# Expert units taken in rounds over all eight experts, with slots and weights on chip

## The diff under test

The 40 units are taken in five rounds: unit j of every expert, then unit j + 1 of every expert. The slots of all experts (x_all, meta_all) and all weights (w1_all, w2_all) have places of their own on chip, with x_all and the output buffers sharing cells with tiles of other stages. The weights are loaded in three transfers during the first stage. A unit's slots come by two transfers, one of 64 numbers and one of the last two numbers of each row, straight into the form that PE reads; the copies into x_flat, meta and b1_in are gone. There are twelve output buffers in place of five, and a unit waits for the buffer of the unit twelve before it. POOL reads all eight counts ahead, sends the first pair of tiles of the first twelve units always, and no longer opens the buffers with five empty scatters. PE, POOL and DVE run the 40 units as straight code; ACT keeps a loop for the middle rounds.

```diff
+RING = 12
...
-    k, local = k + local // (2 * NU), local % (2 * NU)
-    return k, local, 2 * NU * k + local, 2 * k + local // NU, local // NU, local % NU, local % 2
+    j, e = k + local // E, local % E
+    return j, e, E * j + e, e % 2
...
-        w1_in = [sb(f"w1_in{i}", [P, F]) for i in range(2)]
-        w2_in = [sb(f"w2_in{i}", [P, 2, C]) for i in range(2)]
+        w1_all = sb("w1_all", [P, E, F])
+        w2_all = sb("w2_all", [P, E, 2, C])
...
+        x_all = sb("x_all", [P, E, ST, C])
+        x_cells = x_all[:].rearrange("p e s c -> p (e s c)")
+        meta_all = sb("meta_all", [P, E, ST, 2])
+        empty_row = x_cells[:, E * ST * C - ST * ROW:].rearrange("p (s c) -> p s c", c=ROW)
...
+        ys_all = sb("ys_all", [P, RING, UT, C])
+        cf_diag = ys_all[0:C, 0:4, :, :].rearrange("p b i c -> p (b i) c")
...
-        slot_in = [sb(f"slot_in{i}", [P, ST, ROW]) for i in range(2)]
-        x_flat = [sb(f"x_flat{i}", [P, ST * C]) for i in range(2)]
-        meta = [sb(f"meta{i}", [P, ST, 2]) for i in range(2)]
...
-        ys = [sb(f"ys{i}", [P, UT, C]) for i in range(NU)]
+        ys = [ys_all[:, b, :, :] for b in range(RING)]
...
-        def each_pair(engine, body):
+        def each_round(engine, body):
             body(0, False)
-            with engine.Fori(1, E // 2 - 1) as k:
-                body(k, False)
-            body(E // 2 - 1, True)
-        FIRST, OTHERS = slice(0, UT), slice(UT, ST)
+            with engine.Fori(1, NU - 1) as j:
+                body(j, False)
+            body(NU - 1, True)
...
-            def load_slots(k, u):
-                sp.dma_start(slot_in[u][:], slot_rows[bass.ds((2 * k + u) * CAP, CAP), :]
-                             .rearrange("(j p) c -> p j c", p=P)).then_inc(slot_loaded[u], 16)
-            def load_weights(k, u):
-                e = 2 * k + u
-                for a in range(2):
-                    sp.dma_start(w1_in[u][a * C:(a + 1) * C, :], w1[bass.ds(e, 1), :, :]
-                                 .rearrange("a d f -> (a d) f")).then_inc(w_loaded[u], 16)
-                sp.dma_start(w2_in[u][:], w2[bass.ds(e, 1), :, :]
-                             .rearrange("a (h f) c -> f (a h) c", h=2)).then_inc(w_loaded[u], 16)
-            for u in range(2):
-                load_weights(0, u)
+            for a in range(2):
+                sp.dma_start(w1_all[a * C:(a + 1) * C, :, :], w1.rearrange("e d f -> d e f")).then_inc(w_loaded, 16)
+            sp.dma_start(w2_all[:].rearrange("f e h c -> f (e h) c"),
+                         w2.rearrange("e (h f) c -> f (e h) c", h=2)).then_inc(w_loaded, 16)
             for u in range(2):
                 sp.wait_ge(rows_out[u], NG // 2 * S * 16)
-            first = slot_rows[0:CAP, :].rearrange("(j p) c -> p j c", p=P)
-            sp.dma_start(slot_in[0][:, 0:UT, :], first[:, 0:UT, :]).then_inc(first_slots, 16)
-            sp.dma_start(slot_in[0][:, UT:, :], first[:, UT:, :]).then_inc(slot_loaded[0], 16)
-            load_slots(0, 1)
-            with sp.Fori(0, E // 2 - 1) as k:
-                for u in range(2):
-                    sp.wait_ge(x_flat_done, 2 * k + u + 1)
-                    sp.wait_ge(meta_done, 2 * k + u + 1)
-                    load_slots(k + 1, u)
-                    sp.wait_ge(step_mm, y_made((2 * k + u + 1) * NU - 1))
-                    load_weights(k + 1, u)
+            def load_slots(j, e):
+                at = e * CAP + j * UT * P
+                here = slot_rows[at:at + UT * P, :].rearrange("(i p) c -> p i c", p=P)
+                sp.dma_start(x_all[:, e, UT * j:UT * (j + 1), :], here[:, :, 0:C]).then_inc(slot_loaded[e], 16)
+                sp.dma_start(meta_all[:, e, UT * j:UT * (j + 1), :], here[:, :, C:]).then_inc(meta_loaded[e], 16)
+            for j in range(NU):
+                for e in range(E):
+                    wait_past(sp, slot_loaded[e], 16 * j)
+                    wait_past(sp, meta_loaded[e], 16 * j)
+                    load_slots(j, e)
...
-            sent = [pool.alloc_register(f"sent{b}") for b in range(NU)]
-            pool.wait_ge(nowhere_set, 1)
-            for b in range(NU):
-                pool.indirect_dma_start(
-                    out=token_out, out_offset=bass.IndirectOffsetOnAxis(ap=nowhere[:], axis=0),
-                    in_=zero_row[:, 0, :], in_offset=None, bounds_check=last_token, oob_is_err=False).then_inc(y_out[b], 16)
-                pool.reg_mov(sent[b], 16)
-            def landed(b):
+            held = [pool.value_load(counts_held[0:1, e:e + 1], min_val=0, max_val=NTOK) for e in range(E)]
+            sent = [pool.alloc_register(f"sent{b}") for b in range(RING)]
+            for b in range(RING):
+                pool.reg_mov(sent[b], 0)
+            def landed(n):
+                b = n % RING
                 pool.wait_ge(y_out[b], sent[b])
                 pool.sem_inc(y_free, 1)
-            def pair(k, last):
-                for local in range(2 * NU):
-                    u, b = local // NU, local % NU
-                    if b == 0:
-                        held = pool.value_load(counts_held[0:1, bass.ds(2 * k + u, 1)], min_val=0, max_val=NTOK)
-                    pool.wait_ge(y_done, 2 * NU * k + local + 1)
-                    start(scattering)
-                    ids = meta[u][:].bitcast(u32)
-                    def scatter(tiles):
-                        for i in tiles:
-                            pool.indirect_dma_start(
-                                out=token_out, out_offset=bass.IndirectOffsetOnAxis(ap=ids[:, UT * b + i, 1:2], axis=0),
-                                in_=ys[b][:, i, :], in_offset=None,
-                                bounds_check=last_token, oob_is_err=False).then_inc(y_out[b], 16)
-                        pool.reg_add(sent[b], sent[b], 16 * len(tiles))
-                    for tiles in ((0, 1), (2, 3)):
-                        if b == 0 and tiles[0] == 0:
+            def send(j, e):
+                n = E * j + e
+                b = n % RING
+                ids = meta_all[:, e, UT * j:UT * (j + 1), :].bitcast(u32)
+                pool.wait_ge(y_done, n + 1)
+                start(scattering)
+                def scatter(tiles):
+                    for i in tiles:
+                        pool.indirect_dma_start(
+                            out=token_out, out_offset=bass.IndirectOffsetOnAxis(ap=ids[:, i, 1:2], axis=0),
+                            in_=ys[b][:, i, :], in_offset=None,
+                            bounds_check=last_token, oob_is_err=False).then_inc(y_out[b], 16)
+                    pool.reg_add(sent[b], sent[b], 16 * len(tiles))
+                for tiles in ((0, 1), (2, 3)):
+                    if n < RING and tiles[0] == 0:
+                        scatter(tiles)
+                    else:
+                        with pool.If(held[e] > P * (UT * j + tiles[0])):
                             scatter(tiles)
-                        else:
-                            with pool.If(held > P * (UT * b + tiles[0])):
-                                scatter(tiles)
-                    if not (isinstance(k, int) and k == 0 and local < LAG):
-                        landed((b - LAG) % NU)
-            each_pair(pool, pair)
-            for n in range(LAG):
-                landed((NU - LAG + n) % NU)
+                if n >= LAG:
+                    landed(n - LAG)
+            for j in range(NU):
+                for e in range(E):
+                    send(j, e)
+            for n in range(E * NU - LAG, E * NU):
+                landed(n)
...
-            def flatten(k, u, cols=slice(0, ST)):
-                if cols.stop == UT:
-                    act.wait_ge(first_slots, 16)
-                else:
-                    act.wait_ge(slot_loaded[u], 16 * (k + 1))
-                if not (isinstance(k, int) and k == 0):
-                    act.wait_ge(step_mm, slots_turned((2 * k + u - 1) * NU - 1))
-                nc.scalar.copy(x_flat[u][:, C * cols.start:C * cols.stop].rearrange("p (j c) -> p j c", c=C),
-                               slot_in[u][:, cols, 0:C]).then_inc(x_first_flat if cols.stop == UT else x_flat_done, 1)
...
-                    nk, nu = (k, 1) if local < NU else (k + 1, 0)
-                    at = 1 if isinstance(k, int) and k == 0 and local < NU else 0
-                    if local % NU == at and not (last and local >= NU):
-                        flatten(nk, nu)
-            each_pair(act, pair)
+            each_round(act, round_of)
...
-            def note(k, u):
-                e = 2 * k + u
-                dve.wait_ge(slot_loaded[u], 16 * (k + 1))
-                wait_past(dve, y_free, (e - 1) * NU)
-                nc.vector.tensor_copy(meta[u][:], slot_in[u][:, :, C:C + 2]).then_inc(meta_done, 1)
-            def bias_ahead(k, u):
-                nc.vector.tensor_copy(b1_in[u][:], b1_cols[:, bass.ds((2 * k + u) * 2, 2)]).then_inc(b1_done, 1)
-            def scaled(k, local, st):
```

(129 more changed lines are left out.)

5 lines of the change are left out of this document (1 added, 4 removed).

## What the kernel has to compute

```python
x = x + conv_ref(ln_over_channels(x), W, b)      # x: 16 x 64 x 32 x 32, fp32
t = to_tokens(x)                                 # 16384 tokens of 64 channels
h = ln(t); probs = softmax(h @ gate_w + gate_b)  # 8 experts, one (the best) for each token
idx = argmax(probs); prb = max(probs)
pos = rank of the token among those of its expert
kept = pos < 2560                                # ceil(1.25 * 16384 / 8); later tokens get no expert
buf[idx, pos] = h
y = relu(buf @ w1[e] + b1[e]) @ w2[e] + b2[e]    # 64 -> 256 -> 64
t = t + nan_to_num(y[idx, pos] * prb * kept, posinf=1e4, neginf=-1e4)
out = from_tokens(t)
```

## Where the time went without the edit

| | us |
|---|---|
| median of three runs (lowest to highest) | 473.29 (471.14 to 477.65) |
| profiled execution, its own time | 477.85 |
| profiled execution, span | 476.1 |
| busy in the span: PE / DVE / ACT / POOL | 274.7 / 249.3 / 152.8 / 228.1 |
| POOL busy with scatters into slot_rows (128) | 127.1 |
| POOL busy with scatters into token_out (94) | 93.9 |
| mean granted TensorE clock, share of full speed | 0.688 |

### Profiler output for the unedited kernel

One profiled execution on the slowest core, in us unless ns is written; L12 is line 12 of the kernel. 1 busy time (PEld: TensorE's weight loads), 2 busy tenths in 40 slices (PEclk: granted clock), 3 DMA queues, 4 the chain that ended last, 5 costly groups with the idle time before them and its releaser, 6 DMA issues.

```text
span 476.1 us, 5284 instructions
## 1 busy us (share of the span) xinstructions
PE 274.7 (58%) x1503; PEld 190.8 (40%) x1503; DVE 249.3 (52%) x691; ACT 152.8 (32%) x275; POOL 228.1 (48%) x235
## 2 busy tenths in 40 slices
PE   7697264474646755340067997638296282659461
PEld 5566253463545644240024554314153141335151
DVE  5787491765758574651004575606275052347843
ACT  3364233051523323030015555405163042336200
POOL 0106757066573747476763240665417564742300
PEclk9577566575556566565569897956689675759877
DMA  7991202003000000000063133013031030100099
GB/s 237 412 411 60 71 15 71 6 19 98 9 14 6 15 8 16 10 15 12 14 119 68 27 70 74 26 38 72 21 76 41 22 75 14 41 15 6 10 334 371
DMA packets 39096, 36.16 MB, mean 76 GB/s; under 512 B 29035, under 2 KB 31660, under 8 KB 39074
## 3 DMA queue, kind: packets, MB, share of 16 engines
q1 hardware_dynamic: 29474, 25.71, 17.7%
q0 software_dynamic: 7264, 5.87, 4.5%
q10 hardware_dynamic: 2336, 4.33, 2.4%
HBM read 16.23 MB, written 21.36 MB: 79 GB/s over the span
## 4 chain that ended last, share of the span: by engine, by line
another core or an unknown queue 21%; DVE 19%; PE 18%; issue 16%; ACT 12%; POOL 6%; DMA 5%; SPq 1%; ACTq 0%; POOLq 0%; DVEq 0%
PE psD L1208 8%; ACT hid L654 7%; POOL slot_rows L487 6%; DVE squares L766 3%; DMA x_flat<-token_out 2%; PE psX L1195 2%; PE psC L1195 2%; PE psC L1057 2%; DVE rows L863 1%; DVE mix L889 1%; DMA pix<-in_x_dram 1%; DVE mix L884 1%; DVE xn L817 1%; PE psM L1090 1%
## 5 line engine op out<-in xcount | busy, mean ns | idle before, releaser
L487 POOL DMA_INDIRECT slot_rows<-rows,slots x128 | 127.1, 993 | 97.5 <-DVE slots L918 59.2
L523 POOL DMA_INDIRECT token_out<-ys,meta x94 | 93.9, 999 | 105.0 <-DVE ys L997 80.0
L977 DVE TENSOR_TENSOR with_b<-psD,b_all 128x256 f32<-128x256 f32 x40 | 17.0, 424 | 97.5 <-remote 62.7
L1208 PE MATMUL psD<-hid,w_in 128*64 128x256 f32 x320 | 54.3, 470 | 8.8 <-ACT hid L654 7.0
L664 ACT COPY yT<-psD 128x256 f32<-128x256 f32 x40 | 15.0, 374 | 114.0 <-remote 69.7
L1218 PE MATMUL psD<-kc,yT 128*128 128x128 f32 x80 | 18.8, 323 | 53.4 <-ACT yT L664 38.5
L1208 PEld LDWEIGHTS psD<-hid,w_in 128*64 128x64 f32 x320 | 23.3, 164 | 28.8 <-ACT hid L654 13.2
L1218 PEld LDWEIGHTS psD<-kc,yT 128*128 128x128 f32 x80 | 10.9, 162 | 57.5 <-ACT yT L664 40.9
L766 DVE TENSOR_REDUCE squares<-sq 128x16 f32<-128x1024 f32 x16 | 19.4, 1215 | 27.0 <-issue 15.3
L1136 PE MATMUL psD<-kc,x1T 128*128 128x128 f32 x128 | 28.0, 407 | 7.1 <-ACT x1T L600 7.1
L1136 PEld LDWEIGHTS psD<-kc,x1T 128*128 128x128 f32 x128 | 26.0, 310 | 9.9 <-ACT x1T L600 6.2
(11 more groups left out here) (175 smaller groups left out, 537.4 us busy)
## 6 DMA issues: line engine op xcount, KB each, us to landing
slot_rows<-empty_row SPq DMA_DIRECT2D x8, 660.0 KB, 8.1
slot_in<-slot_rows SPq DMA_DIRECT2D x7, 660.0 KB
x_in<-in_x_dram SPq DMA_DIRECT2D x8, 512.0 KB
token_out<-zero_row SPq DMA_DIRECT2D x8, 512.0 KB, 11.0
slot_rows<-rows,slots POOLq DMA_INDIRECT x128
w_in<-in_L_ffn_w_dram SPq DMA_DIRECT2D x24, 64.0 KB
token_out<-ys,meta POOLq DMA_INDIRECT x94
x_in<-token_out SPq DMA_DIRECT2D x2, 512.0 KB, 3.9
```

What stands on the lines that cost most here:

```text
L487: pool.indirect_dma_start(out=slot_rows, out_offset=bass.IndirectOffsetOnAxis(ap=slots[G.u][:, s:s + 1], axis=0), in_=rows[G.u][:, s, :], ...
L523: pool.indirect_dma_start(out=token_out, out_offset=bass.IndirectOffsetOnAxis(ap=ids[:, UT * b + i, 1:2], axis=0), in_=ys[b][:, i, :], in_ ...
L977: nc.vector.tensor_tensor(with_b2[:], psD[:, 512 * w + 2 * P:512 * w + 2 * P + UT * C].rearrange("p (i c) -> p i c", c=C), b2_all[:, bass. ...
L1208: last = nc.tensor.matmul(psD[a * C:(a + 1) * C, 512 * w:512 * w + 2 * P], w2_in[u][:, half, :], hid[w][:, half, a, :], start=(half == 0), ...
```

## Forecast, written ahead of the run

The prediction took POOL and PE working in turn to bound the expert stage (some 191 us); overlapped, it becomes POOL's 121 us plus 3 for landing. 473 - 72 + 6 gives 407 us, range 395 to 428.

## Measured

Faster: a run takes 1.6% less time than it did.

| | before | after |
|---|---|---|
| median of ten runs, us (lowest to highest) | 473.95 (470.22 to 478.92) | 468.58 (462.09 to 471.02) |
| ratio after / before (95% interval) | | 0.9844 (0.9788 to 0.9900) |
| span of the profiled execution, us | 476.1 | 462.2 |
| first and last ys of the expert stage done, us | 254.67 and 451.41 | 255.71 and 433.43 |

The predicted 407 us is far off: the gain is 5.4 us of the median, not 66. The ratio compares fast executions alone, the medians are of all ten, and of the profiled executions that of before (477.85 us) is a slow one and that of after (464.04 us) a fast one. So their spans differ by 13.9 us, more than the medians do.

A forecast was written before the change was run, and what follows sets the result against it.

The forecast's parts named there:

- DVE waits eight times, 62.7 us, for a release that I take to be a landed scatter: Expert stage before: PE runs out of its five buffers and DVE waits 62.7 us for scatters to release them.
- POOL has work from the first unit on; the stage becomes POOL's 121 us: Expert stage in rounds: PE computes late, mostly empty units while POOL clears its backlog; 121 us from about 255 to 376.
- The 3 us for the landing: End of expert stage: 3 us added after POOL's 121 us, so the last stage begins near 380 us.
- PE makes a unit in 2.7 us where nothing holds it, 40 units need about 110 us: Expert stage: PE's unhindered pace of 2.7 us a unit, about 110 us for 40 units.
- The allowance of 6 us for slot transfers and units at the lower clock: Expert stage: 6 us given back for stalls while 80 slot transfers share DMA engines with scatters, and for lower-clock units.
- The rival, 475 us by a clock that stays low or by slot transfers: Expert stage: either paces PE, 40 units take about 200 us; about 475 us; within 2% 0.04, slower by over 2% 0.02.

The follow-up runs named there:

- the run with extra counts: Kernel after, with TensorE also counting up unawaited semaphores at matmuls of first products, slot transpositions and second products; 472.47 us in one execution.

## Looking back

### Why the prediction was wrong

The main cause: while POOL issues indirect DMAs back to back, TensorE's completion signals reach the other engines up to 7.4 us late (10.9 before the change), and every unit needs such a signal before ACT and DVE can go on. With the scatters left out, the kernel after the change takes 391.55 us in place of 468.58 (470.24 on the same chip with the scatters issued and all their rows dropped), and the lateness (from the modelled end of a unit's second product to the copy that waits for its signal), summed over the 40 units, falls from 55.5 to 1.9 us. So TensorE and POOL alternated before the change because of the scatters themselves, not for lack of buffers, and new order and more buffers leave that as it is.

- **"DVE waits eight times, 62.7 us, for a release that I take to be a landed scatter."** This step failed. The waits were for TensorE's signal. With five buffers in place of twelve, all else as after the change, the kernel took 467.18 us, and DVE's named wait for a release was 3.1 us against 3.6 with twelve. The trace of before could have shown it, by two waits between 245 and 446 us:

```profile
ACT yT L664 <- remote: 69.7, 8, 12.6
...
DVE with_b L977 <- POOLq L510: 0.5, 1, 0.5
```

  L510 is where POOL reports a buffer free: 0.5 us. And ACT, which needs no output buffer, had the same eight unnamed waits: each of DVE's eight ended within 0.1 us of one of ACT's. Both wait for TensorE's signal that the same product is done.
- **"POOL has work from the first unit on; the stage becomes POOL's 121 us."** The size of POOL's work was right: 94.8 us busy and 30.2 us between scatters are 125. That it runs beside TensorE was the second step that failed. POOL still idled 68.3 us, since it holds back the engine that must feed it: it scatters what is ready, the signals are late meanwhile, and after the run PE and DVE begin anew. With 94 fills of 0.97 us in place of the scatters no signal was late, and the stage took 141 us from first to last ys in place of 178. So TensorE's signals keep their time beside a busy POOL, but not beside these indirect DMAs. The 3 us for the landing had no row behind them: the last stage's loads began 1.8 us after the last scatter's end.
- **"PE makes a unit in 2.7 us where nothing holds it, 40 units need about 110 us."** Right: without scatters 252.38 to 364.18 us, 112 us.
- **The allowance of 6 us for slot transfers and units at the lower clock.** The transfers cost nothing visible: without scatters the units ran free while the DMA engines were 0.89 busy. The lower clock costs more than was allowed, but follows from the holds: from first to last ys the kernel after takes 65.9 us more than without scatters, of which late signals are 53.6; I put the other 12 to units such as the one of 1.98 in place of 1.08 us after a hold, which no run shows apart (TensorE was busy 126 us there in place of 105). The granted clock of 255 to 435 us was 0.83, without scatters 0.98 up to 365.
- **The rival, 475 us by a clock that stays low or by slot transfers.** Near in time by luck, wrong in both causes: without scatters the transfers ran as before, the clock stayed at 0.98 and no unit was late.
- **Why 1.6% nevertheless.** The late signals sum to 55.5 us in place of 65.6, and the longest is 7.4 us in place of 10.9. That units without scatters now lie between the full ones may be why; this is argued, not shown. With the old order, five buffers and only the slots and weights on chip the kernel took 1.001 times the time of before, and its late signals were 66.3 us.

### What to carry to other kernels

Do not count an engine as free to run beside GpSimd's indirect DMAs until a trace shows it: a run with the scatters left out tells in one go what they cost the other engines, here some 77 us for 94 of them, though no row puts that cost down to them. When two engines wake at the same moment from waits that the profile doesn't name, look for the one signal that both need, and look up whether the release you suspect has a row of its own. More buffers help only where a wait for a buffer is seen.

### What the runs showed of the hardware

- TensorE's signals are held while POOL issues indirect DMAs, whether the rows are written or dropped (55.5 and 57.7 us in sum), and are not held while POOL fills memory for as long (1.7 us). ACT's and DVE's signals are on time meanwhile: the product of 363.71 us starts 0.05 us after ACT's relu, and in all 40 units DVE scales 0.03 us after its own b2 addition, whose signal it awaits. In the kernel after, behind a pause of 2.4 us or more, signals up to 1.9 us into a run of scatters were on time; behind pauses of 0.9 and 1.1 us, products that ended 0.1 us into the run were signalled 6.4 and 3.6 us late. The held signals come out together behind the last scatter of a run (from 292.10 us on, 1.9 us after its end, in the run with extra counts; 0.8 to 2.6 us in the kernels before and after), or singly before. By what path a scatter holds them was not found. The Trainium skill, page Perfetto Trace Analysis, section Tensor Engine Instruction (MATMUL, LD_WEIGHTS), says that the profile estimates a matmul's end and that the signal leaves later, when the memory has acknowledged the writes. The trace agrees that there is a difference: 0.05 us when POOL is quiet, up to 7.4 us under scatters. Whether it is the acknowledgement that comes late, no run shows.
- What looks the same shows in the first stage, where 128 scatters run, 16 of them from 97.54 to 117.76 us with pauses of 0.3 us. Timeline, after:

```profile
106.73 0.37 PE L1025 MATMUL psM<-cgw,x1T 128*128 128x16 f32 x2
...
107.32 0.17 DVE L743 SCALAR_TENSOR_TENSOR rstd<-newton,root 128x16 f32<-128x16 f32 x1
...
110.92 0.39 DVE L788 TENSOR_TENSOR lg<-psM,rstd 128x128 f32<-128x128 f32 x1 [3.43 <-remote]
```

  DVE has its other operand at 107.49 us and PE's product ends at 107.10, yet DVE, which waits for that product's signal, starts at 110.92. What this costs the first stage was not measured.
- A DVE operation with a scalar on 128x256 numbers took 1.11 us beside a POOL fill, 0.28 us otherwise. The Trainium skill, page SBUF — State Buffer, section Who interferes with whom, says that such operations can use ports that VectorE shares with GpSimd and then one waits for the other; the trace agrees with 1.11 against 0.28 us. The same section says that TensorE and ScalarE wait for nobody at these ports, so it does not explain the late signals.
